# A new order of the work of four tiles in 128-wide attention

### Which function is being tuned?

```python
q = _rms_norm((draft_hidden @ Wq.T).reshape(bsz, draft_len, H, HD), q_norm_w).transpose(0, 2, 1, 3)
kv_in = jnp.concatenate([context_hidden, draft_hidden], axis=1)
k = (kv_in @ Wk.T).reshape(bsz, total_len, KVH, HD)
v = (kv_in @ Wv.T).reshape(bsz, total_len, KVH, HD).transpose(0, 2, 1, 3)
k = _rms_norm(k, k_norm_w).transpose(0, 2, 1, 3)
q = _rope(q, draft_position_ids)
k = _rope(k, full_position_ids)
scores = jnp.einsum('bhqd,bhkd->bhqk', q, jnp.repeat(k, N_REP, axis=1)) * SCALE
probs = jax.nn.softmax(scores, axis=-1)
attn = jnp.einsum('bhqk,bhkd->bhqd', probs, jnp.repeat(v, N_REP, axis=1))
return attn.transpose(0, 2, 1, 3).reshape(bsz, draft_len, H * HD) @ Wo.T
...
x = x + _L1_xattn_ref(_layernorm(x, axis=-1), ctx_2048, ...)
```

### What was edited?

One table of periods for every engine.

The three forms (`early`, `mixed`, `late`) and the hardware loop go. Each engine now has one list that is written out for eleven periods, -2 to 8, and in a period works on up to four tiles, n - 1 to n + 2; a step whose tile isn't there is left out. The turns' numbers and banks come from one table (`order`); the two banks alternate, and a turn waits for the copy of the turn two before it. A score, `pv` or projection waits for the single turn or copy that it reads, where some waits before were for several at once. The operations themselves are as before.

```diff
-        FIRST_T, STEP_T = 6, 11
-        T_K, T_P, T_Q, T_H = (0, 1), (2, 3, 4, 6), (5, 7, 8, 10), 9
-
-        def turns(n, u):
-
-            base = n * STEP_T + FIRST_T
-            if type(n) is int and n == NT - 1:
-                base -= 1
-                return base, lambda k: (base + k) % 2
-            return base, lambda k: (u + k) % 2
-
-        def t_q(n, i):
-            return T_Q[i] - (i == 3 and not there(n + 2))
+        PERIODS = range(-2, NT + 1)
+        TURNS = (("Q3", 0), ("K0", 0), ("K1", 0), ("H", 2), ("P0", 0), ("Q0", 1), ("P1", 0), ("Q1", 1), ("P2", 0), ("Q2", 1), ("P3", 0))
+        order = [(what, p + ahead) for p in PERIODS for what, ahead in TURNS if there(p + ahead)]
+        number = {k: j for j, k in enumerate(order)}
+
+        def turn_of(what, n):
+
+            j = number[what, n]
+            return j, j % 2
+
+        def at(n, step, *more):
+
+            if there(n):
+                step(n, *more)
...
-            def step(n1, u1):
-
-                for k in range(4):
-                    add(n1, k)
-                rms_root(n1, 0)
-                add(n1, 4)
-                if type(n1) is not int or 1 <= n1 < NT - 1:
-                    root(n1 + 1, 1 - u1)
-                add(n1, 5)
-                rms_root(n1, 1)
...
+            for n in PERIODS:
+                at(n, add, 1)
+                at(n, add, 2)
+                at(n, rms_root, 0)
+                at(n, add, 3)
+                at(n, add, 4)
+                at(n, rms_root, 1)
+                at(n + 2, root)
+                at(n, add, 5)
+                at(n + 1, add, 0)
...
-            def turned(j, dst, src):
+            def turned(what, n, dst, src):
+                j, _ = turn_of(what, n)
                 act.wait_ge(t_ok, j + 1)
+                if j and order[j - 1][0] == "H":
+                    act.wait_ge(t_out, j)
                 act.activation(dst, src, ACT.Copy).then_inc(t_out, 1)
...
-            def mixed(n, u, n1, u1):
-                base, bank = turns(n, u)
-                square(n1, 0)
-                qk_out(base + T_K[0], 4, bank(T_K[0]))
-                square(n1, 1)
-                qk_out(base + T_K[1], 5, bank(T_K[1]))
-                square(n1, 2)
...
+            for n in PERIODS:
+                at(n, qk_out, "K0")
+                at(n + 1, square, 2)
+                at(n - 1, o_copy, 2)
+                at(n + 1, square, 3)
+                at(n, qk_out, "K1")
+                at(n, exps, 0)
+                at(n - 1, o_copy, 3)
+                at(n + 2, h_out)
+                at(n + 1, square, 4)
+                at(n, exps, 1)
+                at(n + 1, square, 6)
+                at(n + 1, v_copy, 5)
+                at(n, exps, 2)
+                at(n, pt_copy, 0)
+                at(n + 1, qk_out, "Q0")
+                at(n, pt_copy, 1)
+                at(n + 1, v_copy, 7)
+                at(n + 1, qk_out, "Q1")
+                at(n, exps, 3)
+                at(n, o_copy, 0)
+                at(n + 2, square, 0)
+                at(n, pt_copy, 2)
+                at(n + 1, qk_out, "Q2")
+                at(n, o_copy, 1)
+                at(n, pt_copy, 3)
+                at(n + 2, square, 1)
+                at(n + 1, qk_out, "Q3")
...
+            def free(what, n):
+                j, bank = turn_of(what, n)
+                if j >= 2:
+                    pe.wait_ge(t_out, j - 1)
+                return bank
+
...
-            def fill(n, u, k, first=False):
-
+            def fill(n, k):
+                u = n % 2
+                if k == 0:
+                    pe.wait_ge(t_out, turn_of("H", n)[0] + 1)
+                if k == 4:
...
-                pe.wait_ge(*freed[k])
+                if freed[k][1] > 0:
+                    pe.wait_ge(*freed[k])
...
             def scores(n, k):
                 b, half = k // 2, k % 2
-                pe.wait_ge(exp_ok, n * 4 + max(k - 1, 0))
+                if k % 2 == 0:
+                    pe.wait_ge(t_out, turn_of(f"K{b}", n)[0] + 1)
+                if n + k:
+                    pe.wait_ge(exp_ok, n * 4 + max(k - 1, 0))
...
-            def turn_probs(n, k, j, bank):
+            def turn_probs(n, k):
                 pe.wait_ge(e_ok, n * 4 + k + 1)
-                pe.wait_ge(t_out, j - 1)
+                bank = free(f"P{k}", n)
                 for i in range(4):
...
-            def pv(n, u, k, j):
-                pe.wait_ge(t_out, j + 1)
+            def pv(n, k):
+                u = n % 2
+                pe.wait_ge(t_out, turn_of(f"P{k}", n)[0] + 1)
                 if k == 1:
-                    pe.wait_ge(x_ok, n)
-                else:
+                    if n:
+                        pe.wait_ge(x_ok, n)
+                elif n + k:
                     pe.wait_ge(o_out, n * 4 + max(k - 1, 0))
-                if k == 0:
-                    pe.wait_ge(v_out, n * 2 + 2)
+                if k % 2 == 0:
+                    pe.wait_ge(v_out, n * 2 + k // 2 + 1)
...
-            def project(n, u, quarter):
-                if quarter == 0:
-                    pe.wait_ge(o_out, n * 4 + 4)
+            def project(n, quarter):
+                u = n % 2
+                if quarter % 2 == 0:
+                    pe.wait_ge(o_out, n * 4 + 3 + quarter // 2)
...
-            def mixed(n, u, n1, u1):
-                base, bank = turns(n, u)
-
...
+            for n in PERIODS:
+                at(n, turn_qk, "Q3")
+                at(n + 1, fill, 2)
+                at(n, turn_qk, "K0")
+                at(n - 1, pv, 3)
+                at(n + 1, fill, 3)
+                at(n, turn_qk, "K1")
+                at(n, scores, 0)
+                at(n, scores, 1)
+                at(n - 1, project, 0)
+                at(n + 2, turn_h)
+                at(n + 1, fill, 4)
+                at(n - 1, project, 1)
+                at(n + 1, fill, 5)
+                at(n, turn_probs, 0)
+                at(n, scores, 2)
+                at(n + 1, fill, 6)
+                at(n - 1, project, 2)
+                at(n, scores, 3)
+                at(n + 1, turn_qk, "Q0")
+                at(n + 1, fill, 7)
+                at(n, turn_probs, 1)
+                at(n + 1, turn_qk, "Q1")
+                at(n - 1, project, 3)
+                at(n, pv, 0)
+                at(n + 2, fill, 0)
+                at(n, turn_probs, 2)
+                at(n + 1, turn_qk, "Q2")
+                at(n, pv, 1)
+                at(n + 2, fill, 1)
+                at(n, turn_probs, 3)
+                at(n, pv, 2)
...
-            def mixed(n, u, n1, u1):
-                rope(n1, 0)
-                rope(n1, 1)
-                maxes(n, 0)
-                rope(n1, 2)
...
+            for n in PERIODS:
+                at(n - 1, normalise, 3)
+                at(n + 2, norm_a)
+                at(n + 1, rope, 0)
+                at(n, scale, 4)
+                at(n + 1, rope, 1)
+                at(n, scale, 5)
+                at(n + 2, norm_b)
+                at(n + 1, rope, 2)
+                at(n, maxes, 0)
+                at(n + 1, rope, 3)
+                at(n, maxes, 1)
+                at(n + 1, mean_square, 0)
+                at(n, normalise, 0)
+                at(n + 1, rope, 4)
+                at(n, normalise, 1)
+                at(n + 2, low)
+                at(n, maxes, 2)
+                at(n + 1, scale, 0)
+                at(n + 1, scale, 1)
+                at(n + 1, rope, 5)
+                at(n, maxes, 3)
+                at(n, normalise, 2)
+                at(n + 1, scale, 2)
+                at(n + 1, mean_square, 1)
+                at(n + 1, scale, 3)
+                at(n - 1, residual)
```

More of the change, by code:

```diff
@@ L881, in _, with root @@
         def _(pool):
-            def root(n, u):
+            def root(n):
+                u = n % 2
                 pool.wait_ge(var_ok, n + 1)
@@ L926, in own, with h_out @@
                 return t.rearrange("p c (b k) -> p c b k", b=2)
-            def h_out(n, u, j, bank):
+            def h_out(n):
+                u, (j, bank) = n % 2, turn_of("H", n)
                 act.wait_ge(t_ok, j + 1)
@@ L933, in h_out, with qk_out @@
                 act.activation(kv[:, u, 0, :, :, 0:S], own(ctxT[:, :, bass.ds(n * P, P)]), ACT.Copy, scale=H_UP).then_inc(chigh_ok, 1)
-            def qk_out(j, i, bank):
-                if i < 4:
+            def qk_out(n, what):
+                i, (_, bank) = int(what[1]), turn_of(what, n)
+                if what[0] == "Q":
                     dst = QT[:, :, 4 * i:4 * i + 4, :]
-                    turned(j, dst.rearrange("p b h q -> p h b q"), p_t[bank][:, :, :].rearrange("p h (b q) -> p h b q", b=2))
+                    turned(what, n, dst.rearrange("p b h q -> p h b q"), p_t[bank][:, :, :].rearrange("p h (b q) -> p h b q", b=2))
                 else:
-                    turned(j, KT[:, 4 * (i - 4):4 * (i - 4) + 4, :], p_t[bank][:, :, :])
+                    turned(what, n, KT[:, 4 * i:4 * i + 4, :], p_t[bank][:, :, :])
```

(147 more changed lines are left out.)

### Where does the old version spend its time?

How to read it: one execution, slowest core, us unless ns; L and a number is a source line. 1 busy time by engine, 2 the same in 40 slices (tenths; PEclk the granted TensorE clock), 3 DMA queues, 4 the chain that set the end, 5 groups by cost and what they waited for, 6 DMA issues and landing times. The chain is left out here.

```text
span 1014.5 us, 16281 instructions
## 1 busy us (share of the span) xinstructions
PE 832.9 (82%) x5491; PEld 550.5 (54%) x5498; DVE 662.6 (65%) x1420; ACT 517.1 (51%) x1353; POOL 293.4 (29%) x254
## 2 busy tenths in 40 slices
PE   3899877379990688667998889887559999999997
PEld 3677665258780566335666667666424444444443
DVE  3773678668851698378877887762545556656564
ACT  1777764347761456336555655554334545454543
POOL 1111346610004654054433453330021121122110
PEclk9998997599995799699999999999679999999999
DMA  9950001159972210000000000000143444444331
GB/s 309 393 217 2 2 27 53 65 175 311 317 255 63 64 54 11 0 1 1 1 1 1 0 0 1 1 1 1 49 125 109 116 128 117 109 121 128 113 94 42
DMA packets 35400, 90.72 MB, mean 89 GB/s; under 512 B 6406, under 2 KB 8969, under 8 KB 34826
## 3 DMA queue, kind: packets, MB, share of 16 engines
q1 hardware_dynamic: 32266, 81.63, 25.1%
q0 software_dynamic: 3072, 8.30, 2.6%
HBM read 67.71 MB, written 22.29 MB: 89 GB/s over the span
## 5 line engine op out<-in xcount | busy, mean ns | idle before, releaser
L1356 POOL TENSOR_TENSOR m1ws<-m1raw,m1ws 128x768 f16<-128x768 f32 x33 | 55.0, 1668 | 218.7 <-ACT m1raw L1359 218.7
L1666 DVE TENSOR_TENSOR m1sg<-m1sg,m1Wb 128x512 f32<-128x512 f32 x66 | 61.0, 925 | 63.7 <-ACT m1sg L1584 53.2
L890 POOL TENSOR_TENSOR xqr<-xqr,xt 128x512 f32<-128x512 f32 x48 | 61.2, 1276 | 140.2 <-DVE xt L1226 140.2
L1626 PE MATMUL m1pg<-m1hs,m1ws 128*128 128x512 f16 x396 | 97.5, 383 | 3.8 <-PEq L60 3.8
L1588 ACT ACTIVATE m1ap<-m1ac 128x512 f16<-128x512 f32 x66 | 41.6, 630 | 115.6 <-DVE m1ac L1672 115.6
L1637 PE MATMUL m1py<-m1ap,m1ws 128*128 128x512 f16 x396 | 96.3, 379 | 1.7 <-DVE m1ap L1678 1.7
L1626 PE MATMUL m1pu<-m1hs,m1ws 128*128 128x512 f16 x396 | 96.5, 380 | 0.0
L1678 DVE TENSOR_TENSOR m1ap<-m1ac,m1ap 128x512 f16<-128x512 f32 x66 | 45.7, 692 | 45.9 <-ACT m1ap L1588 45.9
L1626 PEld LDWEIGHTS m1pg<-m1hs,m1ws 128*128 128x128 f16 x396 | 38.9, 98 | 51.4 <-issue 5.4
L945 ACT ACTIVATE xsq<-xpr 128x512 f32<-128x512 f32 x48 | 28.8, 600 | 73.7 <-PE xpr L1053 73.6
L1722 POOL DMA_INDIRECT rows<-slots_out,slot x32 | 32.7, 1021 | 113.7 <-DMA slots_out<-m0yo 101.2
(11 more groups left out here) (288 smaller groups left out, 1937.9 us busy)
## 6 DMA issues: line engine op xcount, KB each, us to landing
m1Wb<-wt_dram SPq DMA_DIRECT2D x66, 256.0 KB, 3.9
m1raw<-in_m_w SPq DMA_DIRECT2D x33, 384.0 KB, 4.1
slots_in<-m0h SPq DMA_DIRECT2D x1, 8192.0 KB, 27.0
m0rg<-in_m_wgu SPq DMA_DIRECT2D x16, 512.0 KB, 6.3
m0xg<-slots_in SPq DMA_DIRECT2D x32, 256.0 KB, 4.1
slots_out<-m0yo SPq DMA_DIRECT2D x32, 256.0 KB, 3.6
m0rd<-in_m_wd SPq DMA_DIRECT2D x8, 512.0 KB, 6.6
xwo<-in_x_wo SPq DMA_DIRECT2D x1, 2048.0 KB, 12.0
```

The lines of the kernel that those rows point to most:

```text
L890: pool.tensor_tensor(blk, blk, t2[:, k % 2, :, :], ALU.add).then_inc(add_ok, 1)
L1356: pool.tensor_tensor(ws[:, u, 1, :], raw[:, u, :], ws[:, u, 0, :], ALU.subtract).then_inc(prep_ok, 1)
L1626: ins = pe.matmul(bank[:, :], part(ws, u, sw, c, which), hs[:, sh, c, CH * q:CH * q + CH], start=(k == 0), stop=(k == 5))
L1666: dve.tensor_tensor(sg[:, q, :], sg[:, q, :], Wb[:, u, CH * q:CH * q + CH], ALU.mult).then_inc(sw_ok, 1)
```

### What were the times without the change?

| what | before |
|---|---|
| median of 3 runs | 1024.88 us (1024.39 to 1027.43) |
| the profiled execution's own time | 1016.31 us |
| its span | 1014.5 us |
| first fill of this stage to last (L1053) | 423.9 to 672.0 us |
| busy over the span: PE, DVE, ACT, POOL | 832.9, 662.6, 517.1, 293.4 us |
| busy from 424 to 715 us: PE, DVE, ACT, POOL | 248.40, 214.49, 149.37, 109.74 us |
| mean granted TensorE clock of the whole run | 0.927 |

### What happened to the run time?

Faster: a run takes 4.0% less time than it did.

The kernel after takes 982.6 us (median of 4 runs, 982.02 to 984.94) against 1026.16 us before (4 runs, 1024.39 to 1027.96). The ratio over all runs is 0.9604, with a 95% interval of 0.9555 to 0.9652; by the two medians alone it is 43.6 us less, about twice what was forecast.

What follows compares the result with a forecast made beforehand. TensorE was taken to bound the stage, with VectorE nearly as long: 2.6 us in each of seven periods, 18 us, plus some 2 us in the tail, gave 1005 us from 1026.16, range 995 to 1018 in 8 of 10 cases.

Steps and rivals of the forecast that it cites:

- TensorE bounds the stage, and its gaps are waits for VectorE: Eight-tile stage: TensorE busy 31.73 of 35 us, idle mainly before transposes of probabilities VectorE has not normalised, 24.7 us in all.
- the new period of 30.5 us: From one tile's projection to the next tile's: 33.07 us falls to 30.5, 2.6 us less in each of seven periods.
- The floor: TensorE's work in one period: 30.0 us; closing every gap would save 3.1 us a period, 22 us over about seven.
- VectorE as the next limit: VectorE's work in a period: 26.2 us rises to about 27.5 beside GpSimd's additions, nearly as long as TensorE's with semaphore waits.
- the head keeps its time: Start of the stage, before the steady periods: claimed unchanged in time, as were the stages around.
- 2 us in the tail: Last tile, TensorE busy 9.89 of 15 us: projections spread between its steps should give some 2 us.
- The way to a slower kernel: Fixed order makes TensorE and VectorE wait in turn: 2 us more idle in each of eight periods, 1041 us; slower 0.09.

### Why was the prediction right in its direction and wrong in its size?

**The main cause.** TensorE bounds the stage, and the new order, together with waits for single turns and copies, leaves it no idle time between tile 2's first fill and tile 7's: 144.44 us busy of 144.44, where it was 149.01 of 165.14. Neither half does it alone: the old order with the finer waits took 1021.7 us, the new order with three of these waits put back to what they were (each for several turns or copies at once) 1014.9, both together 982.6, and the kernel before 1023.4 to 1026.2 beside them. The hardware loop had no part in it: written out alone, 1024.3 us.

**TensorE bounds the stage, and its gaps are waits for VectorE: right.** Over the whole stage the wait for normalised probabilities, 24.7 us before, is 0.2 us.

**Wrong: the new period of 30.5 us, 2.6 us less in each of seven.** It measured 28.89, 4.14 us less. Two terms were mis-sized.

- The floor, that is the shortest period that TensorE's work allows. The prediction took it from the engine's busy share, 31.73 of 35 us, that is 30.0 us a period. The five periods before hold 149.01 / 5 = 29.80 us of busy time a period, and the same work without gaps takes 28.89. The busy time contains the modelled end of the last matmul ahead of each gap, and such an end vanishes when another matmul follows at once. The floor stands in the starts: a fill of six 512-wide products begins at 534.02 and the next block at 535.32 us, 217 ns for each, where each is recorded as 379 ns long. The Trainium skill, "TensorE: Matmul & The Clock Gate", section "Part 1: The HAM clock gate", gives 215.7 ns from start to start for 512 columns at the higher clock; the trace agrees. The trace before holds the same floor: 96 products a period at 216 ns from start to start, 32 at 112 and 42 at 109 (medians) make 28.9 us.
- VectorE as the next limit. Its busy time was to rise to 27.5 us a period, since scales and normalisations would stand beside GpSimd's additions, and to hold the period at 30.5. It fell, from 134.20 / 5 = 26.84 to 131.93 / 5 = 26.39 us. The collisions moved: the normalising product fell from 1133 to 751 ns on the mean, the normalisation of x rose from 402 to 1359 ns (medians), and GpSimd's additions from 1276 to 1489 ns on the mean. VectorE has 2.5 us of a period to spare, and TensorE never waits for it there.

The collisions of before were themselves part of TensorE's gaps. Of the 32 normalising products before, 14 began 0.11 us or so behind the start of an addition and took 1.70 us; the other 18 took 0.69. After, only two are clearly longer than that (1.81 and 1.25 us).

```profile
573.02 1.26 POOL L890 TENSOR_TENSOR xqr<-xqr,xt 128x512 f32<-128x512 f32 x1 [3.56 <-DVE xt L1226]
573.13 1.70 DVE L1254 TENSOR_TENSOR xE<-xE,xrc 128x512 f32<-128x512 f32 x1
```

When TensorE began to turn these probabilities, at 574.96 us, it had stood idle for 1.59 us. Such a product stands ahead of one of TensorE's two waits for probabilities in each of the five periods before. So up to 1.0 us of the 4.14 us a period may come from the new order of VectorE and GpSimd rather than from TensorE's own; that was not tried apart.

**Wrong: the head keeps its time.** Up to tile 2's first fill it was 59.37 us and is 47.65. Seven blocks, 28 matmuls in all, moved behind that point (207 matmuls, now 179), some 4.3 us by their starts, so the head itself gives about 7.4 us: tile 1's first two fills now stand among the turns of tile 0's queries, and the granted clock in the head rises from 0.87 to 0.93. By these clocks at most 4.4 us of the 7.4 are the clock's (an estimate: 59.37 x 0.13 less 47.65 x 0.07).

**Wrong: 2 us in the tail.** The term was read from one stretch of 15 us with 5.1 us idle, while from tile 7's first fill to the end TensorE stood idle for 67.39 - 56.13 = 11.3 us, 8.8 of them in waits for normalised probabilities; after, it has none of these waits there. From tile 7's first fill to the end it was 67.39 us and is 58.11 with those 28 matmuls more, about 13.6 us less; 4.1 of them are the last full period's. Reordering the last tile in the old order alone gave 2.4 us. How the other 7 divide between the rest of the order and the clock (0.97, now 1.00) was not tried apart and stays open.

The sum of the three stretches, 7.4 + 20.7 + 13.6 = 41.7 us, is the stage's gain. The forecast, seven periods of 2.6 us and 2 us in the tail, comes to 2.6, 13.0 and 4.6 us in the same stretches, if one of the seven periods is put to the head and one to the tail. So the tail was missed by most, 9.0 us, then the five periods by 7.7 and the head by 4.8.

**The way to a slower kernel**, a third fill that waits for a rotation, does not occur in the periods after, because two fills stand a period ahead. With these two put back to the start of the period of their tile's other fills TensorE waited 1.86 us a period in just that place, the period became 30.93 us and the kernel took 997.7 us.

**What was left out: the waits' own place in the gain.** The prediction gave the finer waits no part in it. In the new order the projection of a tile follows the next tile's first scores at once, while the fourth copy that it reads stands behind four exponentials of that tile on ScalarE. With the three waits joined again (first scores for both key blocks, first product with V for both copies of V, first quarter of the projection for all four copies) TensorE stood idle for 2.12 us there and 0.74 us ahead of the scores in each period; a period took 32.28 us where the granted clock stayed at 1.00, and 33.96 us in the other four of five, where it fell to a mean of 0.67 over the next 5.2 us.

### What carries over to other kernels?

Read an engine's floor from the starts of work that follows without a gap, not from its busy share: here the two differ by 3%, a fifth of the period's gain. When blocks are moved forward in an in-order list, look at every wait that covers more than the block reads; three such waits cost some 3 us where they stood, and 32 of the 43.6 us where they went. Put work that depends on nothing recent, here two fills of the next tile, in front of the block whose input comes last.

### What did the runs show of the hardware?

A gap can cost more than its length, and not each time. Gaps of up to 1.6 us before left the granted clock at 1.00 over the five periods, and so did a gap of 1.86 us in each of them when two fills a period were put late in the new order. With joint waits in the new order TensorE stood idle for 0.74 us and, after two blocks of scores, for 2.12 us more; in four of five periods the granted clock of the next 5.2 us was 0.67 on the mean (0.50, the lower of its two levels, from 564.2 to 567.3 us of one) and the period 33.96 us, in the fifth it stayed at 1.00 and the period was 32.28 us. The gap of 0.74 us alone left it at 1.00.

VectorE and GpSimd hold each other up on some work in SBUF, and which one suffers depends on who begins. Before, a normalising product that began 0.11 us behind an addition took 1.70 us for 0.69, and the addition kept its 1.26 us. The timeline after:

```profile
541.97 0.68 DVE L1176 TENSOR_TENSOR xqr<-xqr,xsr 128x512 f32<-128x512 f32 x1
...
542.13 1.65 POOL L892 TENSOR_TENSOR xqr<-xqr,xt 128x512 f32<-128x512 f32 x1 [2.31 <-DVE xt L1162]
...
542.57 1.36 DVE L1135 TENSOR_SCALAR xhn<-x,xmv 128x256 f32<-128x256 f32 x1
```

The scale began first and kept its 0.68 us, and the addition behind it took 1.65 us where others take 1.26; the normalisation then ended at 543.93 us, behind the addition's end at 543.78, and took 1.36 us for 0.40. The Trainium skill, "SBUF — State Buffer", section "Who interferes with whom", says that the second of two such operations waits until the first is finished, so that the order of issue decides which one is slowed. The trace agrees as to who is slowed; the normalisation ended only 0.15 us behind the addition, so less than its whole 0.40 us came after it.
